# Softplus moved within the attention step, and router logits of the experts in column tiles

## The diff under test

In the attention, ScalarE's softplus of step c is made in step c itself, after the gradient's squares and the copy of the key and value projections, between two table loads written by hand (one set for both the exponential and the logarithm, then the set of the silu). The decay scan of step c + 1 goes behind the key norms on VectorE. In the experts, the logits of four of the five token tiles are computed with the gate columns (32 wide, `gate_c`) as the stationary operand, each tile in its own quarter of TensorE's columns; ScalarE copies the 128 x 128 result to SBUF, TensorE turns it, and VectorE reads logits from the turned form and from the fifth tile. Beside it the low and high pieces of the next pair's first up weights come one slice later.

```diff
@@ experts, VectorE
             def shifted_logits(g):
-                dve.wait_ge(logits_done, g + 1)
-                v.tensor_copy(lg[:], ps[:, 5, 0:PT * E].rearrange("p (i e) -> p i e", e=E)).then_inc(lg_copied, 1)
+                dve.wait_ge(lg_turned, g + 1)
+                v.tensor_copy(lg[:, 0:PT - 1, :],
+                              ps[:, 5, P:2 * P].rearrange("p (i w) -> p i w", w=GATE_COLS)[:, :, 0:E])
+                v.tensor_copy(lg[:, PT - 1, :], ps[:, 5, 2 * P:2 * P + E]).then_inc(lg_copied, 1)
...
-                if i == 1 and not last:
-                    low_piece(g + 1, UP[0], f)
+                if i == 1 and f and not last:
+                    low_piece(g + 1, UP[0], f - 1)
...
-                    if f == 0:
+                    if f == 2:
                         shifted_logits(g)
-                    elif f == 3:
+                    elif f == 5:
                         probability(g, first)
...
                 if not last:
+                    low_piece(g + 1, UP[0], KF - 1)
                     norm(g + 1)
@@ experts, ScalarE
+            def logits_along(g):
+                act.wait_ge(logits_done, g + 1)
+                s.copy(along[:], ps[:, 5, 0:P]).then_inc(lg_along, 1)
...
                     relu(g, 1, f, first)
-                    if f == 2:
+                    if f == 0:
+                        logits_along(g)
+                    elif f == 4:
                         exponentials(g)
-                    if not last:
-                        high_piece(g + 1, UP[0], f)
+                    if f and not last:
+                        high_piece(g + 1, UP[0], f - 1)
...
                 if not last:
+                    high_piece(g + 1, UP[0], KF - 1)
@@ experts, TensorE
-                for j in range(PT):
-                    for k in range(KH):
-                        last = mm(ps[:, 5, j * E:(j + 1) * E], normedT[:, k, j * P:(j + 1) * P], t["gate_w"][:, k, :],
-                                  start=(k == 0), stop=(k == KH - 1))
+                for k in range(KH):
+                    for j in range(PT - 1):
+                        mm(ps[j * GATE_COLS:(j + 1) * GATE_COLS, 5, 0:P], t["gate_c"][:, k, :],
+                           normedT[:, k, j * P:(j + 1) * P], start=(k == 0), stop=(k == KH - 1))
+                for k in range(KH):
+                    last = mm(ps[:, 5, 2 * P:2 * P + E], normedT[:, k, (PT - 1) * P:PT * P], t["gate_c"][:, k, 0:E],
+                              start=(k == 0), stop=(k == KH - 1))
                 last.then_inc(logits_done, 1)
+            def turn_logits(g):
+                pe.wait_ge(lg_along, g + 1)
+                nc.tensor.transpose(ps[:, 5, P:2 * P], along[:], t["ident"][:]).then_inc(lg_turned, 1)
...
+                        if i == 1 and f == 2 and k == 0:
+                            turn_logits(g)
@@ attention, VectorE, step
                     ends(c + 1, 1 - par, first)
-                    decay_scans(c + 1)
                 output_mean(c, 0)
...
                     key_norms(c + 1, 1 - par)
+                    decay_scans(c + 1)
                 gated_output(c, par, 0)
@@ attention, ScalarE
-            def thetas(c, par, first):
+            def exponentials(c, par, first):
                 act.wait_ge(gate_read, 4 * c + 4)
...
                 s.activation(theta_log[:], theta_log[:], ACT.Exp, scale=-1.0).then_inc(t_exp, 1)
+
+            def logarithms(c):
                 act.wait_ge(t_exp, c + 1)
                 s.activation(theta_log[:], theta_log[:], ACT.Ln, bias=1.0).then_inc(t_ln, 1)
@@ attention, ScalarE, step
                 gradients(c)
-                if first:
-                    thetas(c, par, True)
                 if not last:
                     kv_projection(c + 1)
+                s.preload_act_table_set("natural_log_exp_and_others")
+                exponentials(c, par, first)
+                logarithms(c)
+                s.preload_act_table_set("silu_and_others")
                 if not first:
                     result_turned(c - 1, 0)
...
                 if not last:
-                    thetas(c + 1, 1 - par, False)
                     keys(c + 1, False, final)
```

More of the change, by code:

```diff
@@ L296, in experts @@
     lg = sb("lg", [P, PT, E])
+    along = sb("along", [P, P])
     lmax = sb("lmax", [P, PT])
@@ L320, in experts @@
     lg_copied = sem("lg_copied")
+    lg_along, lg_turned = sem("lg_along"), sem("lg_turned")
     lmax_done = sem("lmax_done")
```

## The computation

```python
x = x + 0.5 * ffn(layernorm(x))
x = x + attn(layernorm(x))
x = x + 0.5 * ffn(layernorm(x))

# ffn: top-1 of E=8 experts, capacity 320
logits = tokens @ gate_w
probs = softmax(logits)
...
h = relu(einsum('ecd,edf->ecf', expert_input, w1))
expert_output = einsum('ecf,efd->ecd', h, w2)

# attn: chunks of 128 tokens, a gradient memory of two 64 x 64 matrices
alpha = (sigmoid(hidden @ aW.T + ab) * 0.1).mean(-1)
eta   = (sigmoid(hidden @ eW.T + eb) * 0.9 + 0.05).mean(-1)
theta = (softplus(hidden @ tW.T + tb) * LR).mean(-1)
# per chunk: g = clipped gradient of sum((silu(k W1) W2 - v)^2), then per token
Sm = et * Sm - tt * gt
Wm = (1.0 - at) * Wm + Sm
# and per chunk: retrieved = silu(q W1t) W2t; out = rmsnorm(retrieved Wo) * gate
```

## The kernel as it stood

| | |
|---|---|
| median of three runs | 828.28 us (826.87 to 830.45) |
| profiled execution, its own time | 828.48 us |
| span of its trace | 826.5 us |
| TensorE matmuls busy | 701.9 us (85%) |
| TensorE weight loads busy | 609.8 us (74%) |
| VectorE busy | 596.4 us (72%) |
| ScalarE busy | 447.9 us (54%) |
| GpSimd busy | 243.2 us (29%) |

### Profiler output for the unedited kernel

One profiled execution on the slowest core, in us unless ns is written; L12 is line 12 of the kernel. 1 busy time (PEld: TensorE's weight loads), 2 busy tenths in 40 slices (PEclk: granted clock), 3 DMA queues, 4 the chain that ended last, 5 costly groups with the idle time before them and its releaser, 6 DMA issues. The chain is left out here.

```text
span 826.5 us, 15666 instructions
## 1 busy us (share of the span) xinstructions
PE 701.9 (85%) x5694; PEld 609.8 (74%) x5694; DVE 596.4 (72%) x1355; ACT 447.9 (54%) x1103; POOL 243.2 (29%) x202
## 2 busy tenths in 40 slices
PE   5649999996878989899898998989948259999996
PEld 2239999995667768788787986879737048999995
DVE  0758877851799878888788887887762668876761
ACT  1415556550656686665866668665452425555550
POOL 0043522204304061340713407133052044611202
PEclk9958999998998989899998999989979758999999
DMA  9938824522301012040221303103011715715300
GB/s 342 412 116 305 305 72 186 177 56 83 103 2 52 1 62 94 12 142 2 88 69 32 122 2 104 52 2 102 2 52 52 254 34 166 254 54 196 121 14 33
DMA packets 58227, 89.30 MB, mean 108 GB/s; under 512 B 6960, under 2 KB 49072, under 8 KB 58032
## 3 DMA queue, kind: packets, MB, share of 16 engines
q1 hardware_dynamic: 46176, 70.28, 24.7%
q0 software_dynamic: 3840, 10.49, 3.8%
q10 hardware_dynamic: 8144, 7.61, 3.0%
HBM read 74.73 MB, written 22.02 MB: 117 GB/s over the span
## 5 line engine op out<-in xcount | busy, mean ns | idle before, releaser
L621 PE MATMUL ps<-moe_normedT_high,weights_high_up 128*128 128x320 f32 x256 | 86.2, 337 | 5.6 <-DVE moe_normedT_low L446 4.2
L622 PE MATMUL ps<-moe_normedT_low,weights_high_up 128*128 128x320 f32 x256 | 83.2, 325 | 0.0
L623 PE MATMUL ps<-moe_normedT_high,weights_low_up 128*128 128x320 f32 x256 | 83.2, 325 | 0.0
L1093 POOL TENSOR_TENSOR att_o_rs<-att_o_mean,minus_half 128x4 f32<-128x4 f32 x16 | 16.2, 1013 | 210.2 <-DVE att_o_mean L1344 210.2
L474 DVE SCALAR_TENSOR_TENSOR moe_hidden_low<-ps,moe_hidden_high 128x256 fp32r<-128x256 f32 x128 | 53.9, 421 | 33.4 <-ACT moe_hidden_high L584 29.0
L621 PE MATMUL ps<-weights_high_down,moe_hidden_high 128*128 128x256 f32 x256 | 73.3, 286 | 0.0
L623 PE MATMUL ps<-weights_high_down,moe_hidden_low 128*128 128x256 f32 x256 | 71.4, 279 | 0.0
L622 PE MATMUL ps<-weights_low_down,moe_hidden_high 128*128 128x256 f32 x256 | 71.4, 279 | 0.0
L562 ACT CAST weights_high_down<-weights_raw_down 128x256 fp32r<-128x256 f32 x96 | 35.0, 406 | 44.4 <-DMA weights_raw_down<-in_w 30.8
L621 PEld LDWEIGHTS ps<-moe_normedT_high,weights_high_up 128*128 128x128 f32 x256 | 51.9, 203 | 8.7 <-DVE moe_normedT_low L446 4.4
L583 ACT ACTIVATE moe_shared<-ps 128x64 f32<-128x64 f32 x128 | 28.8, 225 | 51.2 <-PE ps L623 46.2
(11 more groups left out here) (301 smaller groups left out, 2107.3 us busy)
## 6 DMA issues: line engine op xcount, KB each, us to landing
weights_raw_up<-in_w SPq DMA_DIRECT2D x16, 1024.0 KB, 9.9
weights_raw_down<-in_w SPq DMA_DIRECT2D x16, 1024.0 KB, 9.7
first_xt<-in_xT SPq DMA_DIRECT2D x8, 1024.0 KB, 7.4
weights_rows<-x SPq DMA_DIRECT2D x8, 1024.0 KB, 5.5
out_x<-weights_rows SPq DMA_DIRECT2D x8, 1024.0 KB, 4.4
weights_rows<-x ACTq DMA_DIRECT2D x7, 1024.0 KB, 5.6
weights_rows<-x SPq DMA_DIRECT2D x2, 512.0 KB, 4.2
weights_raw_up<-in_w_x SPq DMA_DIRECT2D x1, 768.0 KB
```

Of the source, the lines that this page charges most:

```text
L621: mm(dst, high_l, high_r, start=start, stop=False)
L622: mm(dst, high_l, low_r, start=False, stop=False)
L623: return mm(dst, low_l, high_r, start=False, stop=stop)
L1093: g.tensor_tensor(o_rs[:, n], o_mean[:, n], t["minus_half"][:, n], ALU.pow).then_inc(o_rs_ready, 1)
```

## Forecast, written ahead of the run

TensorE was taken to set the pace in the experts; in the attention, ScalarE's moved softplus and VectorE's late scan were weighed against TensorE's waits. 828.3 - 7.8 (experts) + 4 (attention) gave about 824.5 us, between 814 and 835.

## Timing with the edit

New time over old: 1.0172, so slower.

The changed kernel took 842.73 us (median, 840.22 to 845.31) beside 827.79 us (825.35 to 831.95) of the kernel before: a ratio of 1.0172, 95% interval 1.0148 to 1.0195; ten executions of each. It is slower by 14.9 us. The profiled execution took 841.22 us, its trace spans 839.2 us.

What follows compares the result with a forecast made beforehand.

Steps and rivals of the forecast that it cites:

- 0.9 forecast: Attention, six middle steps: about 0.9 us lost in each; with a little won in the first step, +4 us.
- The experts: Router logits in column tiles in the experts: 0.8 to 1.1 us saved a pair, 6.5 to 9 us over eight pairs.
- The softplus in the step: ScalarE in an attention step: 4.5 us put back ahead of a copy, 1.5 free, 3 a new stall of TensorE.
- so of 5.7 us about 2 come out: End of an attention step: 5.7 us leave ScalarE, but VectorE's key norms and decay scan let only about 2 count.
- A little won in the first: First attention step: a small gain, given no size of its own, within the attention's +4 us.
- The other side: Attention: tail gives back only 0.5 us, 3 us stall whole in seven steps; +17 against 7, near 838 us; slower 0.23.

## Review

### Why the prediction was wrong

Forecast were 824.5 us, between 814 and 835, and most likely a little faster; measured were 842.73. **The main cause: in each of the attention's six middle steps TensorE reaches the new state 2.7 us later, because the late decay scan makes its first turn of the previous result late (0.7 us later instead of some 2 earlier) and because the way from there to the second turn takes 5.6 us for 3.7, at a lower granted clock or held up by ScalarE's copy behind the softplus.** That makes 16.3 us, and the first step adds 5.8. Of the 18 us between forecast and measurement about 11 are in the middle steps (2.72 us lost in each, 0.9 forecast) and about 7 in the first, by the traces. With the logits in column tiles alone the kernel took 819.1 us; with the softplus moved as well 839.35; with the decay scan moved as well, and the softplus not, 849.04; with both 842.73.

**The experts: right.** Forecast was a gain of 0.8 to 1.1 us a pair, 7.8 us in all. To the next up product the logits took 1.04 us for 2.14, and a turn came on top; with that part alone the kernel was 8.9 us faster than before.

**The softplus in the step: right in what it gives and in its stall, with one term missing.** The prediction said that about 2 us come out at the end of the step, that 1.5 of the 4.5 us put back on ScalarE are free ahead of the copy of the first turned half, and that 3 are a new stall of TensorE's second turn. With the decay scan put back alone, the first turn did come 1.9 us earlier than in the kernel before (27.2 us into the step for 29.0), and the second turn's wait for the copy was 20.6 us in seven steps, 2.9 each. What the prediction put at nothing is TensorE's clock behind that wait: from the second turn to the new state it took 5.6 us for 3.7, at a granted clock of 0.54 to 0.72, between its two levels of 1.2 and 2.4 GHz. One such stretch with the scan back, and the same work in the kernel before (stretch, its length, busy time of TensorE, weight loads, VectorE, ScalarE and GpSimd, granted clock, DMA share, GB/s):

```profile
423.15:429.64 6.49, 6.49 (x21) 5.43 (x22) 6.41 (x24) 4.32 (x5) 2.01 (x1) 0.54 0.47 138
```

```profile
411.35:415.01 3.66, 3.66 (x21) 3.13 (x20) 2.98 (x8) 3.17 (x3) 1.34 (x1) 1.00 0.81 273
```

Putting the softplus behind that one copy took the kernel from 839.35 to 826.85 us with the same work and the same table loads, so here the order costs, not the length. Even then nothing is won over the kernel with neither move: the middle steps are 50.97 us for 50.87, since the gradient that needs theta now comes late and holds the new state 1.3 to 1.5 us. The Trainium skill ("ScalarE: Activation LUTs", section "What ACT_TABLE_LOAD costs") puts a load at about 1283 ns and a drain of about 1380 ns for each switch of sets; the trace agrees on the load, 1.28 us, and shows no such drain, since the load starts 0.02 us after the pass before it and the next pass 0.01 us after it.

**The step that failed: "so of 5.7 us about 2 come out" at the end of the step, with the scan late.** At the key norms 2.5 us came out (15.8 us into the step instead of 18.3). Behind them stands the scan of 2.28 us, and at the first half of the gated output, the normed output times its gate, 0.3 us were left (18.6 for 18.9; with the scan put back 16.8). At the hidden gradient they were gone (26.8 instead of 26.3), and TensorE's first turn, which needs the second gated half, came 0.7 us later than before. The prediction counted the 2.28 us of the late scan on VectorE, but not what reads the scan. GpSimd's two kinds of products start only behind it (it waited 4.29 us), and behind them in one queue stand its sum, which adds the first gated half to the tokens, and its power, the inverse root that the second gated half needs. In four of the six middle steps the power starts right behind that sum; in the other two it waits for VectorE's mean, which is late because the same sum held a VectorE instruction ahead of it (2.52 and 2.76 us for 0.69). In the changed kernel TensorE waited 21.7 us in seven turns for the gated output:

```profile
PE ps L1900 <- DVE att_GATES L1373: 21.7, 7, 4.4
...
PE ps L1900 <- ACT weights_raw_down L1622: 5.2, 5, 1.8
```

In the kernel before, the lines of these turns were:

```profile
PE ps L1875 <- POOL weights_rows L1100: 2.4, 2, 1.3
...
PE ps L1875 <- DVE att_GATES L1351: 2.7, 1, 2.7
```

With the softplus at its old place and the scan late, cutting GpSimd's first product from 2.35 to 0.46 us, by leaving out seven of eight batches, took the kernel from 849.04 to 833.14 us, and a middle step from 54.74 to 53.08 (50.87 with neither moved). That shows GpSimd's queue as one way by which the late scan costs, for 1.7 of its 3.9 us a step.

**Between the turns: the lower clock or the softplus.** From the first to the second turn the changed kernel takes 5.4 to 6.1 us in each middle step, the kernel before 3.7. In four of the six steps TensorE has waited 3.4 to 3.6 us for the gated output, the granted clock of the stretch is 0.57 to 0.74, and the wait for the copy is at most 0.25 us. In the other two the wait was 1.4 and 1.9 us and the clock stayed 1.00; there the copy behind the softplus holds the second turn 1.8 us. One step of each kind, and then the same stretch of the kernel before:

```profile
362.44:367.89 5.45, 5.44 (x21) 4.27 (x21) 5.00 (x10) 5.35 (x7) 4.01 (x3) 0.69 0.37 125
416.47:422.13 5.66, 3.89 (x21) 3.04 (x21) 5.08 (x10) 5.56 (x7) 4.13 (x3) 1.00 0.37 126
```

```profile
407.70:411.35 3.65, 3.65 (x21) 3.08 (x21) 3.51 (x7) 3.35 (x4) 3.06 (x3) 1.00 0.04 14
```

**Why the two costs don't add.** In the changed kernel ScalarE makes the softplus while TensorE waits for the gated output, so the wait for the copy shrinks from 20.6 to 5.2 us: the first stall hides the second. Undo the scan, and the second one stands there in full. Undo the softplus instead, and the scan itself starts 2.5 us later (18.9 us into the step for 16.4), and with it the power (29.3 for 26.9) and the first turn (32.1 for 29.7).

**The first step: wrong in sign.** "A little won in the first" was a loss of 5.8 us. There the kernel before made the softplus while ScalarE waited for TensorE's projection; the changed one makes it behind the projection's copy, so theta is late and TensorE idles 2.17 us ahead of the new state. TensorE's timeline of the changed kernel:

```profile
257.02 0.40 PE L1712 MATMUL ps<-att_xT_high,att_w_low 128*128 128x512 f32 x1
259.60 0.46 PE L1848 MATMUL ps<-weights_raw_up,att_MIX 128*128 128x128 f32 x2 [2.17 <-DVE att_grad_w L1351]
```

and its windows around that place, the columns as above:

```profile
257.00:260.00 3.00, 0.83 (x6) 0.43 (x4) 2.83 (x7) 2.92 (x4) 0.00 (x0) 1.00 0.00 0
260.00:265.00 5.00, 5.00 (x29) 5.00 (x27) 4.92 (x21) 2.24 (x2) 1.90 (x1) 0.56 0.00 0
265.00:270.00 5.00, 5.00 (x30) 4.88 (x30) 4.97 (x8) 0.81 (x2) 0.52 (x2) 0.50 0.01 3
```

The same work in the kernel before (261.74 to about 267):

```profile
262.00:267.00 5.00, 5.00 (x48) 5.00 (x46) 4.92 (x20) 2.37 (x2) 2.20 (x2) 1.00 0.00 0
```

After the idle stretch the granted clock is 0.56 and 0.50, its lower level of 1.2 GHz, and the new state takes 9.5 us (259.60 to the next kind of product at 269.08) instead of about 5.4. So a gradient that is 1.4 us later (27.68 us into the step for 26.25) costs 5.8, and some 4 of them are the lower clock. The first step is as long with the scan put back (48.61 us), and 42.09 with the softplus put back: this loss is the softplus's alone.

**The other side was named.** The sentence on the slower outcome gave late products on GpSimd and a stall of 3 us left whole in seven steps, and from them 838 us. The first of the two came true. The stall didn't stay whole (5.2 us in five turns), and the lower clock and the first step, which it left out, brought the kernel past 838: that the number is near is in part luck. Its weight was too low, since the trace of before already had GpSimd's products, sum and power in one queue.

**What stays open.** How much of the late scan's cost is VectorE's order: about 2.2 us a step remain with GpSimd's product cut, and a kernel with the scan late and GpSimd's queue free wasn't tried. In that trace both have a part: the slope of the hidden layer, ahead of the mean that the power waits for, starts 1.0 us later on VectorE and is then held some 1.4 us beside GpSimd's sum. Why the granted clock fell behind some waits and not behind others of the same length isn't shown either.

### What to carry to other kernels

When a block of work moves within an engine's order, look for what stands directly behind its new place and who waits for that: here one copy of 1 us, behind 4.6 us of softplus, held TensorE 2.9 us a step, and swapping the two took 12.5 us off the kernel. Behind a new wait of TensorE look at the granted clock too: work of 3.7 us took up to 6.5 there. When a producer moves later, follow all its readers through their own queues; a reader on another engine with work of its own behind it (GpSimd's sum and power) carries the delay to places that never touch the moved result. And test two moves of one change one at a time and together: two stalls in one stretch hide each other, so undoing one of them can look like no effect at all.

### What the runs showed of the hardware

**A tiny VectorE instruction can wait out the rest of a GpSimd instruction, and it is booked as busy.** VectorE's mean over 128x4 numbers takes 0.17 us in the kernel before. In the changed kernel it took 2.35 us, from 357.16 to 359.51, while GpSimd's sum of 128x1024 ran until 359.48 (356.65 + 2.83); in all four middle steps where it is that long it ends 0.03 us after that sum. In the other two a slope of 128x512 ahead of it was held instead, 2.52 and 2.76 us for 0.69. The Trainium skill ("SBUF — State Buffer", section "Who interferes with whom") states that VectorE contends with GpSimd in a two-port mode, and with two inputs in SBUF where GpSimd reads SBUF, and that in a two-port mode whoever issues first has the shared ports for the whole instruction while the other blocks; the slope has two inputs in SBUF, the mean one, and that the mean ran in such a mode no run shows, but the 2.35 us agree. The means and the slopes together are 14.9 of VectorE's 15 us more of busy time; such waits show in the mean duration of a group and not in any list of waits.

**The granted clock stayed low through nearly 10 us of full work.** After an idle stretch of 2.17 us in the first step it was 0.56 and then 0.50 from 260 to 270 us, with TensorE busy all the time with small fp32 products. With only the scan put back, the turn behind a wait of 2.65 us took 1.94 us for 1.07. The wait alone doesn't tell: with only the softplus put back, a wait of 3.46 us ahead of the first turn left the clock at 1.00 up to the second (414.02 to 417.75), and one of 3.49 us in another step was followed by 0.55.
